# A last pair of batches with its own buffers, banks and instruction lists, and a preparation that loads W_lang in quarters

## The edit

The last pair no longer uses the shared buffers: its kernel matrices lie in hT_raw and x_blk, its values and turned kernels in m_hi and m_lo, its x in xq, and it has PSUM banks, semaphores and instruction lists of its own. Its layer norm goes row tile by row tile, with part of the small steps on VectorE and the last store issued in two queues. In the preparation W_lang is loaded in quarters, two splits of W_grav stand earlier, the turning of x of pair 0 stands later, and 8 matmuls instead of 14 warm TensorE up.

```diff
+        def last_wk(b, what):
+            if what == KER:
+                return hT_raw[:, NT * b:NT * (b + 1)].rearrange("p k n -> p (k n)")
...
+        def last_x(b):
+            return xq[:, b].rearrange("p (t d) -> p t d", t=NT)
+        def last_junk(b, t):
+            return last_wk(b, (COS, GAUSS)[t])
...
-        w_loaded = [[sem(f"w_loaded{i}{h}") for h in range(2)] for i in range(3)]
+        w_loaded = [[sem(f"w_loaded{i}{h}") for h in range((DT, 2, 2)[i])] for i in range(3)]
...
-        TURN_AT = {prep_units.index((UPPER, G, 1)): 0, prep_units.index((WVO, None, 0)): 1}
-        SPLIT_AT = {prep_units.index((UPPER, G, 2)): 0, prep_units.index((WVO, None, 1)): 1}
+        TURN_AT = {prep_units.index((UPPER, G, DT - 1)): 0, prep_units.index((MIRROR, G, 2)): 1}
+        SPLIT_AT = {prep_units.index((WVO, None, 0)): 0, prep_units.index((WVO, None, 1)): 1}
...
+        def last_gram_bank(b, g):
+            return (pbank(2 * DT + 2 + g), x_bank[g])[b]
+        def last_kt_bank(b):
+            return pbank(2 * DT + b)
+        def last_kv_bank(b, t):
+            return (kv_bank, x_bank)[b][t]
...
-        WARM = 14
+        WARM = 8
...
+        def load_quarter(queue, k):
+            queue.dma_start(raw[L][:, k], w_lang[k * P:(k + 1) * P, :]).then_inc(w_loaded[L][k], 16)
+        def part_loaded(i, k):
+            return w_loaded[i][k if i == L else k // 2]
...
-            load_w(sp, L, w_lang, 0)
+            for k in (0, 2):
+                load_quarter(sp, k)
...
+            def load_last(b):
+                sp.wait_ge(xT_ready, upto(PAIRS - 2, 2, b + 1))
+                sp.dma_start(last_x(b), x_v[2 * (PAIRS - 1) + b]).then_inc(last_loaded[b], 16)
+            def store_last(b, t):
+                sp.wait_ge(last_normed[b][t], 1)
+                sp.dma_start(out_v[2 * (PAIRS - 1) + b][:, t], last_x(b)[:, t]).then_inc(last_stored, 16)
...
             load_x(q, 0)
             load_x(q, 1)
+            load_last(0)
+            load_last(1)
             spill_k(q, 0)
             return_k(q, 0)
             spill_k(q, 1)
+            return_k(q, 1)
             store(q - 1, 0)
             store(q - 1, 1)
             store_r(p, 0)
-            return_k(q, 1)
             spread_r(p, 0)
             store_r(p, 1)
             spread_r(p, 1)
+            store(q, 0)
+            store(q, 1)
+            store_last(0, 0)
+            store_last(0, 1)
+            store_last(1, 1)
             for b in range(2):
-                load_x(p, b)
-                store(q, b)
-            for b in range(2):
-                store(p, b)
-            for b in range(2):
-                sp.wait_ge(y_moved[b], 16 * (PAIRS + 1))
+                sp.wait_ge(y_moved[b], 16 * PAIRS)
+            sp.wait_ge(last_stored, 2 * 16 * NT)
...
+            def last_spread(b, t):
+                pool.wait_ge(last_var_ready[b][t], 1)
+                nc.gpsimd.tensor_tensor(last_rstd[:, b, t:t + 1], last_rstd[:, b, t:t + 1], minus_half[:, t:t + 1],
+                                        ALU.pow).then_inc(last_rstd_ready[b][t], 1)
+            q = PAIRS - 2
+            for b in range(2):
+                mean(q, b)
+            for b in range(2):
+                layer_norm(q, b)
+            for b in range(2):
+                for t in range(NT):
+                    last_spread(b, t)
...
+            for k in range(2):
+                weight_hi(G, k)
             for u in range(PREP):
                 if u in SPLIT_AT:
                     turn_hi(0, 0, SPLIT_AT[u])
                 prep_hi_part(u)
                 kind, g, i = prep_units[u]
-                if kind == UPPER and g == L:
-                    weight_hi(G, i)
+                if kind == UPPER and g == L and i < 2:
+                    weight_hi(G, 2 + i)
...
             p = PAIRS - 1
             q = p - 1
-            pair(p, 1)
+            proj_hi_part(p, 0)
+            proj_hi_part(p, 1)
+            squares(q - 1, 0)
+            proj_hi_part(p, 2)
+            proj_hi_part(p, 3)
+            gauss(q, 1)
+            gauss_scaled(q, 0)
+            proj_hi_part(p, 4)
+            squares(q - 1, 1)
+            proj_hi_part(p, 5)
+            gauss_scaled(q, 1)
+            proj_hi_part(p, 6)
+            normalise(q - 1, 0)
+            proj_hi_part(p, 7)
+            normalise(q - 1, 1)
+            proj_hi_part(p, 8)
+            kt_hi_part(q, 0)
+            save_x(p, 0, 0)
+            save_x(p, 0, 1)
+            kt_hi_part(q, 1)
+            centre(p, 0)
+            save_x(p, 1, 0)
+            save_x(p, 1, 1)
+            last_gauss(0)
             centre(p, 1)
-            gauss(p, 0)
-            proj_hi_part(p, 8)
+            squares(q, 0)
+            last_gauss(1)
             proj_hi_part(p, 9)
-            gauss_scaled(p, 0)
-            kt_hi_part(q, 1)
-            gauss(p, 1)
-            squares(q, 0)
-            kt_hi_part(p, 0)
+            last_gauss_scaled(0)
             proj_hi_part(p, 10)
+            last_kt_hi_part(0)
+            last_gauss_scaled(1)
+            squares(q, 1)
+            proj_hi_part(p, 11)
+            last_kt_hi_part(1)
             normalise(q, 0)
-            gauss_scaled(p, 1)
-            proj_hi_part(p, 11)
-            kt_hi_part(p, 1)
-            squares(q, 1)
             normalise(q, 1)
             for b in range(2):
-                squares(p, b)
-                normalise(p, b)
+                for t in range(NT):
+                    last_squares(b, t)
+            for b in range(2):
+                last_normalise(b, 0)
+            act.wait_ge(last_normed[1][0], 1)
+            act.dma_start(out_v[2 * p + 1][:, 0], last_x(1)[:, 0]).then_inc(last_stored, 16)
...
+            for k in range(2):
+                weight_lo(G, k)
             for u in range(PREP):
                 prep_lo_part(u)
                 kind, g, i = prep_units[u]
-                if kind == UPPER and g == L:
-                    weight_lo(G, i)
+                if kind == UPPER and g == L and i < 2:
+                    weight_lo(G, 2 + i)
                 if u in SPLIT_AT:
                     turn_lo(0, 0, SPLIT_AT[u])
...
                 nc.vector.tensor_tensor(dst, src, hi.bitcast(F32), ALU.subtract).then_inc(proj_ready, 1)
...
+            def last_gram_sum(b, g):
+                dve.wait_ge(last_turned[b][g], 1)
+                dve.wait_ge(turned, upto(PAIRS - 1, 2, 2))
+                nc.vector.tensor_tensor(last_wk(b, (COS, GAUSS)[g]).rearrange("p (t n) -> p t n", t=NT),
+                                        last_gram_bank(b, g)[:].rearrange("p (t n) -> p t n", t=NT),
+                                        x_plain(b)[:, :, g], ALU.add).then_inc(last_gram[b][g], 1)
...
+            def last_residual(b, t):
+                dve.wait_ge(last_out[b], t + 1)
+                dve.wait_ge(last_loaded[b], 16)
+                nc.vector.scalar_tensor_tensor(
+                    out=last_x(b)[:, t], in0=last_kv_bank(b, t)[:], scalar=1.0, in1=last_x(b)[:, t], op0=ALU.mult, op1=ALU.add,
+                    accum_out=last_mean[:, b, t:t + 1]).then_inc(last_added[b][t], 1)
+                dve.wait_ge(last_added[b][t], 1)
+                nc.vector.tensor_tensor(last_mean[:, b, t:t + 1], last_mean[:, b, t:t + 1], minus_one_by_d[:, t:t + 1],
+                                        ALU.mult).then_inc(last_mean_ready[b][t], 1)
+            def last_variance(b, t):
+                dve.wait_ge(last_sq_ready[b][t], 1)
+                nc.vector.tensor_scalar(last_rstd[:, b, t:t + 1], last_rstd[:, b, t:t + 1], 1.0 / D, LN_EPS, ALU.mult,
+                                        ALU.add).then_inc(last_var_ready[b][t], 1)
+            def last_shifts(b, t):
+                dve.wait_ge(last_rstd_ready[b][t], 1)
+                dve.wait_ge(last_mean_ready[b][t], 1)
+                nc.vector.tensor_tensor(last_shift[:, b, t:t + 1], last_mean[:, b, t:t + 1], last_rstd[:, b, t:t + 1],
+                                        ALU.mult).then_inc(last_shift_ready[b][t], 1)
+            def last_scale(b, t):
+                dve.wait_ge(last_shift_ready[b][t], 1)
+                nc.vector.tensor_scalar(last_x(b)[:, t], last_x(b)[:, t], last_rstd[:, b, t:t + 1], last_shift[:, b, t:t + 1],
+                                        ALU.mult, ALU.add).then_inc(last_normed[b][t], 1)
             p = PAIRS - 1
...
             p = PAIRS - 1
             q = p - 1
-            pair(p, 1)
+            proj_lo_part(p, 0)
+            gram(q, 0, L)
+            cosine_masked(q, 0)
+            gauss_masked(q, 0)
+            row_factors(q, 0)
+            turn_x(q, 1)
+            proj_lo_part(p, 1)
+            gram(q, 1, G)
+            proj_lo_part(p, 2)
+            inverse_masked(q, 1)
+            kernel_sum(q, 0)
+            gram(q, 1, L)
+            cosine_masked(q, 1)
+            proj_lo_part(p, 3)
+            gauss_masked(q, 1)
+            row_factors(q, 1)
+            proj_lo_part(p, 4)
```

(248 more changed lines are left out.)

47 lines of the change are left out of this document (16 added, 31 removed).

## The computation

```python
# x: (32, 256, 512) f32; adj: (256, 256), about 0/1, with a diagonal of ones; four 512x512 weights
z_l = x @ W_lang.T;  z_g = x @ W_grav.T;  v = x @ W_V.T
A_l = relu(normalised(z_l) @ normalised(z_l).T) * not_eye
A_g = exp(-dist2(z_g, z_g) / (2 sigma^2)) * not_eye
K_l = A_l * adj / max(rowsum(A_l * adj), 1e-8);  K_g = the same with A_g
K = w * K_l + (1 - w) * K_g           # w = sigmoid(gate_logit), sigma = exp(log_sigma)
out = layernorm(x + (K @ v) @ W_O.T)  # over the last axis, eps 1e-5
```

## Baseline

| | |
|---|---|
| time, median of 3 (lowest to highest) | 706.07 us (705.94 to 707.54) |
| profiled execution, own time / span | 705.9 us / 704.1 us |
| TensorE busy, VectorE, ScalarE, GpSimd | 679.8 (97%), 515.9 (73%), 366.3 (52%), 135.0 us (19%) |
| chain that ended last | TensorE 92%, ScalarE 3%, VectorE 2%, DMA 1% |
| first matmul of the preparation / of W_VO | at 7.0 us / at 28.2 us |
| last matmul ends | at 690.8 us |
| 668.0 to 681.4 us | TensorE busy 8.45, VectorE 12.02 of 13.4 us, granted clock 0.99 |
| 681.4 to 691.0 us | TensorE busy 7.96 of 9.6 us, mean granted clock 0.83 |
| matmuls of 512 columns | 0.23 us apart; 0.43 us for seven of them from 681.6 us on |

### Profiler output for the unedited kernel

One profiled execution on the slowest core, in us unless ns is written; L12 is line 12 of the kernel. 1 busy time (PEld: TensorE's weight loads), 2 busy tenths in 40 slices (PEclk: granted clock), 3 DMA queues, 4 the chain that ended last, 5 costly groups with the idle time before them and its releaser, 6 DMA issues.

```text
span 704.1 us, 10990 instructions
## 1 busy us (share of the span) xinstructions
PE 679.8 (97%) x3026; PEld 561.9 (80%) x3026; DVE 515.9 (73%) x1382; ACT 366.3 (52%) x707; POOL 135.0 (19%) x284
## 2 busy tenths in 40 slices
PE   8899999999999999999999999999999999999971
PEld 7788888888888888888888888888888888888751
DVE  4554868788788868788697878778787878778571
ACT  4434445645466554645456564546555564545545
POOL 3302021111222121112222022122222111122212
PEclk9999999999999999999999999999999999999997
DMA  9221736373665547374664557364554647262322
GB/s 293 54 58 36 218 98 187 120 207 108 198 177 157 172 156 201 104 206 122 194 177 145 169 164 205 108 191 137 186 170 146 184 149 199 80 196 94 106 89 90
DMA packets 141446, 106.50 MB, mean 151 GB/s; under 512 B 40048, under 2 KB 115568, under 8 KB 141424
## 3 DMA queue, kind: packets, MB, share of 16 engines
q1 hardware_dynamic: 140864, 104.66, 49.6%
q0 software_dynamic: 288, 1.05, 0.4%
q10 hardware_dynamic: 272, 0.52, 0.2%
HBM read 65.80 MB, written 40.40 MB: 151 GB/s over the span
## 4 chain that ended last, share of the span: by engine, by line
PE 92%; ACT 3%; DVE 2%; DMA 1%; issue 1%; POOL 1%; ACTq 0%; POOLq 0%; DVEq 0%
PE bank L1041 90%; PE bank L1063 2%; ACT y L638 1%; DMA xs<-in_L_gnn_W_lang 1%; ACT junk_a L630 1%; DMA out_y<-y 0%; DVE y L938 0%; POOL rstd L493 0%; DVE p_lo L732 0%; ACT xs L588 0%; DVE work L905 0%; DVE v_lo L791 0%; ACT kt_hi L621 0%; DVE hT_lo L755 0%; DVE hT_raw L718 0%
## 5 line engine op out<-in xcount | busy, mean ns | idle before, releaser
L1041 PE MATMUL bank<-hT_lo,m_hi 128*128 128x512 f32 x512 | 168.0, 389 | 0.0
L577 ACT CAST p_hi<-bank 128x512 fp32r<-128x512 f32 x128 | 73.6, 588 | 107.0 <-PE bank L1041 107.0
L1041 PE MATMUL bank<-hT_hi,m_lo 128*128 128x512 f32 x320 | 124.5, 389 | 0.0
L791 DVE TENSOR_TENSOR p_lo<-bank,p_hi 128x512 fp32r<-128x512 f32 x128 | 85.3, 687 | 41.1 <-ACT p_hi L577 39.4
L1041 PEld LDWEIGHTS bank<-hT_lo,m_hi 128*128 128x128 f32 x512 | 96.1, 188 | 19.9
L577 ACT CAST v_hi<-bank 128x512 fp32r<-128x512 f32 x64 | 34.7, 590 | 135.3 <-PE bank L1041 135.3
L1041 PE MATMUL bank<-wvo_hi,hT_hi 128*128 128x512 f32 x256 | 99.9, 390 | 0.0
L1041 PE MATMUL bank<-wvo_lo,hT_hi 128*128 128x512 f32 x256 | 99.6, 389 | 0.0
L1041 PE MATMUL bank<-wvo_hi,hT_lo 128*128 128x512 f32 x256 | 99.6, 389 | 0.0
L1041 PE MATMUL bank<-p_hi,hT_hi 128*128 128x512 f32 x256 | 99.6, 389 | 0.0
L1041 PE MATMUL bank<-p_lo,hT_hi 128*128 128x512 f32 x256 | 99.6, 389 | 0.0
(11 more groups left out here) (111 smaller groups left out, 1200.4 us busy)
## 6 DMA issues: line engine op xcount, KB each, us to landing
x_blk<-in_x SPq DMA_DIRECT2D x128, 128.0 KB, 3.0
x_nat<-in_x SPq DMA_DIRECT2D x32, 512.0 KB, 4.5
out_y<-y SPq DMA_DIRECT2D x32, 512.0 KB, 3.0
x_spill<-xs SPq DMA_DIRECT2D x30, 512.0 KB, 3.4
xq<-x_spill SPq DMA_DIRECT2D x120, 128.0 KB, 2.9
k_spill<-work SPq DMA_DIRECT2D x30, 256.0 KB, 2.2
work<-k_spill SPq DMA_DIRECT2D x120, 64.0 KB, 2.1
r_row<-r_spill SPq DMA_DIRECT2D x32, 128.0 KB, 3.4
```

The source lines that it names most:

```text
L577: nc.scalar.copy(dst, src).then_inc(proj_hi, 1)
L791: nc.vector.tensor_tensor(dst, src, hi.bitcast(F32), ALU.subtract).then_inc(proj_ready, 1)
L1041: last = pe.matmul(dst, lhsT, rhs, start=(n == 0), stop=(n == len(steps) - 1))
```

## Timing with the edit

Faster: a run takes 2.9% less time than it did.

| | before | after |
|---|---|---|
| time, median of 4 runs each in one comparison | 706.01 us (705.92 to 707.54) | 686.14 us (685.90 to 686.30) |
| profiled execution, own time / span | 705.9 / 704.1 us | 686.16 / 684.4 us |
| first matmul of the preparation / of W_VO | 7.04 / 28.23 us | 5.59 / 24.08 us |
| first matmul of the projections | 39.85 us | 35.70 us |
| last matmul ends | 690.83 us | 677.31 us |

The ratio is 0.9713, interval 0.9697 to 0.973: 2.9% faster.

The account below looks back on a forecast made before the run. TensorE, busy for 97% of the span, was taken to bound the kernel. Preparation -2.5, last pair -7 and end -6 took 706.1 to 690.6 us; the prediction was 690.5 us, range 686.5 to 697.0.

Parts of the forecast that it names:

- Side: Whole kernel: faster was given a chance of 0.95, same 0.02, slower 0.03.
- The feared way to a slower kernel: Last pair: VectorE's new order starves the projections' PSUM banks; four or five 2 us gaps, lowered clock, ending near 709.
- Preparation: Work before the first real matmul and the preparation's gaps: -2.5 us, from W_lang quarters and later turning of x.
- Both terms: Preparation: shorter wait for a 256 KB W_lang quarter, about 1 us; turning of x moved behind the blocks, about 1.5 us.
- Moving x behind the blocks: Preparation: turning x and its low part, 1.16 and 1.13 us of VectorE, leave the chain, freeing about 1.5 us.
- Last pair: TensorE's waits for v_lo and two kt_lo, plus 1.4 us of lower clock, largely go: 7 of some 8.7 us.
- End: After TensorE's last matmul: -6 us, from x already in xq (-3.7) and the chain by row tile (about -2.5).
- the 3.7 us put on the wait: End: last image's residual waits for x, loaded behind image 0's store; with x already in xq, -3.7 us.

## Afterwards

### Why the kernel became 20 us faster, and where the prediction was right or wrong

The kernel went from 706.01 to 686.14 us because TensorE, which bounds it, starts 1.45 us earlier and no longer waits in the preparation and in the last pair, 13.5 us together, and because the work behind its last matmul takes 6.2 us less. The largest part, 9.4 us, is the last pair. There TensorE had waited 3.3 us for the low part of the last values, 1.7 and 1.5 us for two turned kernels and 0.8 us for x, 7.3 together, and seven matmuls behind the longest wait had been 0.43 us apart instead of 0.23, at the 1.2 GHz level: 1.4 us. TensorE in the kernel before, two of its waits, and the matmuls behind the longest:

```profile
PE bank L1142 <- ACT xs L588: 0.8, 1, 0.8
...
681.41 0.80 PE L1041 MATMUL bank<-v_hi,kt_hi 128*128 128x512 f32 x1 [3.28 <-DVE v_lo L791]
682.00 0.63 PE L1041 MATMUL bank<-v_lo,kt_hi 128*128 128x512 f32 x1
682.43 0.63 PE L1041 MATMUL bank<-v_hi,kt_lo 128*128 128x512 f32 x1
682.86 0.63 PE L1041 MATMUL bank<-v_hi,kt_hi 128*128 128x512 f32 x1
```

After the change there is no wait of TensorE behind its first matmul, and the granted clock was 1.00 from 668.0 to 677.3 us, nearly to its end. At least 4.0 of the 9.4 us are order, and hardly any of it is room in SBUF. Moving a few steps in the lists of ScalarE and VectorE, in the kernel before and without any buffer, gave 4.75 us by itself, 4.0 of it in this stretch. Giving the last pair's values, turned kernels and kernel matrices their shared buffers back, in the kernel after, cost 0.5 us of TensorE's time there. What of the rest, some 5 us, is owed to the PSUM banks of its own and what to the rest of the new order, that of TensorE among it, was not tried.

Point by point:

- Side: faster was forecast, and it was. The bound was rightly read, though "almost without a gap from 7.0 us" holds only from 28.2 us on. The feared way to a slower kernel, kernel turns ahead of the last subtractions that starve the banks, did not occur: no bank was waited for. Its price did not add up either: four or five gaps of 2 us are 8 to 10 us on top of 690.6, so 709 us needed another 8 us or more of lowered clock, where the one gap of 3.3 us in the kernel before had cost 1.4.
- Preparation, forecast -2.5, measured -4.15 (4.2 to 4.5 with the old preparation put back alone). Both terms were mis-sized. The first matmul came 1.45 us earlier and not 1.0. A 256 KB quarter was waited for 3.26 us where the 512 KB half took 4.71. The fewer warming matmuls are a condition of this: the 14 of the kernel before ended at 6.72 us, later than the 5.59 us at which the first matmul now starts; eight end at 5.17. The Trainium skill ("DMA: Bandwidth & Descriptors", "Anatomy of one DMA", for transfers issued by GpSimd) puts a transfer at about 2.0 us and its bytes at 436 GB/s, by which halving one saves 0.6 us (an estimate from that page). The trace showed more, with two such transfers and the next weights in flight, issued by SyncE and ScalarE. Moving x behind the blocks was put at 1.5; the trace before showed waits of 0.5, 0.5 and 1.0 us of TensorE in that stretch, 2.0 together. With only the turns of x put back among the blocks, the first matmul of W_VO came 2.4 us later (26.45 against 24.08 us) and the kernel took 689.51 us, so the turns are worth 2.4 of the 4.15 us, and the quarters, the earlier splits of W_grav and the fewer warming matmuls, which were not separated, the other 1.8. The 1.5 was taken from the durations of VectorE on the chain and discounted, where TensorE's own waits were there to be summed.
- Last pair, forecast -7 of a possible 8.7, measured -9.4. This is the largest miss, 2.4 us. The terms that the forecast names add to 7.9 us; 8.7 is reached only with the wait of 0.8 us for x before the transposes, which it does not name. Then 1.7 us were held back on the argument that VectorE, busy 12.0 of 13.4 us, would be late again. It was not: it was nearly as full, busy for 18.50 of the 21.30 us from 656.0 to 677.3 in the kernel after, and TensorE waited for nothing. With the order alone changed, in the kernel before, VectorE was busy for 13.19 of the same 13.4 us, and a later wait did grow, from 1.5 to 2.2 us; that is 0.7 us given back and not 1.7. The 0.7 us of the 9.4 that waits and clock leave over may be the slower restarts after each wait (the first two matmuls behind the last wait are 0.33 us apart, not 0.23); no run isolates them.
- End, forecast -6, measured -6.2: the size was right by luck, as the mechanism was wrong. The last residual was said to wait for its x, loaded behind a store. The trace before has that load issued at 680.8 us and landed 3.3 us later, ten us before the residual. What the load waits for in the code is the sum that last read x_nat, and not the store of y, which the description of the kernel before names; the residual itself waited for that store, which had to leave y. And that wait was worth nothing: with the sum in place, in x_nat, and nothing else, the time was 706.16 us against 706.48, ratio 0.9999 (0.9989 to 1.001). ScalarE squared image 1 only behind the normalising of image 0, which ended at 696.15 us, when the late residual and its mean were just done too (696.17). With that order changed too it was 703.52 us, ratio 0.996, and the stretch behind the last matmul was 3.0 us shorter. So the 3.7 us put on the wait were 3.0 us of two conditions together, and the rest of the 6.2 us, 3.2, belongs to the row tiles and the earlier end of the pair before, which were not separated.

The total fell outside the range because the terms of the preparation and of the last pair were both too small: 1.65 + 2.37 + 0.18 = 4.2 us of the 4.36 us between 690.5 and 686.14. Either of the two misses alone would have left the time inside the range.

### What to carry to other kernels

Where one engine is busy for 97% of the span and the loops have no gap, sum all of that engine's own waits at the two ends, with the matmuls at the lower clock behind them, and try the order of the lists before buying buffers: order alone gave 4.75 us here, three kinds of buffers about 0.5. A wait that ends last in the chain is worth only the distance to the next condition behind it: look up when the engine that takes over would have been free. Here a wait of 6.8 us was worth nothing until ScalarE's order was changed with it.

### What the runs showed of the hardware

The granted clock answered the same gaps differently from run to run. In the kernel before, from 22 to 29 us, TensorE was busy for 5.05 of 7.0 us, with no gap longer than 1.0 us, and in the profiled execution the clock stayed at 1.00. It did so too, with the same gaps, in the two kernels before that had the last pair's sum put in place. The profiled executions of three others had it down: 0.79 in that stretch with the turns put back, and 0.77 and 0.78 in the next seven us with the changed order and with the old preparation. From the first matmul of W_VO to the first projection those three took 13.0 to 13.2 us instead of 11.6. The row of the one with the old preparation:

```profile
29.00:36.00 7.00, 7.00 (x26) 5.60 (x27) 2.08 (x4) 0.68 (x2) 0.00 (x0) 0.78 0.00 0
```

That is 1.4 to 1.6 us, and the times have a step of about that size, with the clock beside it. In the two comparisons of the experiments the kernel before ran 21 times: six runs took 707.4 to 707.9 us with a granted clock of 0.987 to 0.990 over the span, and fifteen 705.7 to 706.8 us with 0.991 or 0.992. With the old preparation one run took 692.36 us at 0.995 and three 690.6 to 690.7 us at 0.998. The four runs of the kernel after, which has no such gaps, lie within 0.4 us, at 0.998 or 0.999. The Trainium skill ("TensorE: Matmul & The Clock Gate", "What's actually happening") has the clock at either 1.2 or 2.4 GHz, by how busy the engine has lately been; the trace agrees on the two levels, with matmuls of 512 columns 0.43 or 0.23 us apart. So the slower runs had the lower clock, as far as the means over the span show; that each lost it in this stretch is an inference, as only the profiled executions show where the clock fell.
